# Value matmuls in sets of 256 queries, and expert rows turned on VectorE, in an attention and mixture-of-experts layer

**Profiler page.** One profiled execution on the slowest core, in us unless ns is written; L12 is line 12 of the kernel. 1 busy time (PEld: TensorE's weight loads), 2 busy tenths in 40 slices (PEclk: granted clock), 3 DMA queues, 4 the chain that ended last, 5 costly groups with the idle time before them and its releaser, 6 DMA issues.

```text
span 638.5 us, 15898 instructions
## 1 busy us (share of the span) xinstructions
PE 569.0 (89%) x6404; PEld 210.0 (33%) x6404; DVE 204.3 (32%) x493; ACT 519.3 (81%) x487; POOL 86.0 (13%) x95
## 2 busy tenths in 40 slices
PE   2968987888999999999999999999999999888885
PEld 1431211112333334343443434334334344321213
DVE  6844550202213324333332423334233112100053
ACT  2749789789888888888788888888888798889991
POOL 5100063345000000000000000000000000047600
PEclk9968998799999999999999999999999999999999
DMA  7531051212643132232323232232322310011202
GB/s 233 175 127 67 8 159 53 65 34 80 180 142 107 57 114 88 83 88 72 100 86 84 78 93 89 79 91 54 117 88 83 88 45 10 15 30 50 55 1 68
DMA packets 42333, 53.27 MB, mean 83 GB/s; under 512 B 6748, under 2 KB 31862, under 8 KB 42002
## 3 DMA queue, kind: packets, MB, share of 16 engines
q1 hardware_dynamic: 39762, 47.73, 25.4%
q0 software_dynamic: 2048, 4.20, 2.3%
q10 hardware_dynamic: 448, 0.30, 0.2%
HBM read 38.55 MB, written 13.63 MB: 82 GB/s over the span
## 4 chain that ended last, share of the span: by engine, by line
PE 56%; ACT 19%; issue 16%; DVE 3%; DMA 3%; SPq 2%; ACTq 0%; DVEq 0%
PE ps L1302 23%; ACT big L671 16%; PE ps L1283 15%; PE ps L1218 5%; PE ps L1228 5%; ACT cs L663 2%; PE ps L1111 2%; PE ps L1205 1%; PE ps L1309 1%; PE ps L1319 1%; DMA acc<-in_L_attn_x 1%; DMA qk_parts<-store 1%; DVE store L757 1%; PE ps L1258 1%; PE ps L1096 1%
## 5 line engine op out<-in xcount | busy, mean ns | idle before, releaser
L671 ACT ACTIVATE big<-ps 128x1536 f32<-128x1536 f32 (+1 forms) x410 | 480.7, 1247 | 83.8 <-PE ps L1283 83.3
L1302 PE MATMUL ps<-big,vh 128*32 128x512 f32 x2048 | 279.0, 606 | 0.0
L1283 PE MATMUL ps<-qa,ka 49*128 49x512 f16 x896 | 164.5, 390 | 39.8 <-ACT big L671 33.7
L1283 PEld LDWEIGHTS ps<-qa,ka 49*128 49x128 f16 x896 | 38.9, 94 | 243.1 <-ACT big L671 219.1
L1302 PEld LDWEIGHTS ps<-big,vh 128*32 128x32 f32 x2048 | 65.7, 110 | 55.5 <-issue 46.1
L978 DVE TENSOR_REDUCE m<-ps 128x1 f32<-128x512 f32 x64 | 44.3, 692 | 87.0 <-PE ps L1319 87.0
L1218 PE MATMUL ps<-xgT,store 128*32 128x128 f32 x1716 | 66.8, 277 | 0.4 <-DMA store<-in_L_ffn_w 0.4
L554 POOL COPY vh<-vaug 128x144 f32 x16 | 6.6, 411 | 418.5 <-PE ps L1302 400.9
L1218 PEld LDWEIGHTS ps<-xgT,store 128*32 128x32 f32 x1716 | 45.8, 109 | 27.9 <-issue 27.2
L925 DVE SCALAR_TENSOR_TENSOR cs<-cs,ps 128x384 f32<-128x384 f32 x39 | 21.6, 554 | 71.1 <-ACT cs L663 71.1
L572 POOL DMA_INDIRECT slots_x<-attnT,slot x32 | 33.7, 1052 | 78.4 <-PE ps L1302 76.6
(11 more groups left out here) (168 smaller groups left out, 240.3 us busy)
## 6 DMA issues: line engine op xcount, KB each, us to landing
store<-in_L_ffn_w SPq DMA_DIRECT2D x39, 352.0 KB, 3.0
store<-in_L_ffn_w SPq DMA_DIRECT2D x39, 192.0 KB, 3.3
qk_parts<-store SPq DMA_DIRECT2D x8, 512.0 KB
qa<-qk_parts SPq DMA_DIRECT2D x27, 128.0 KB
slots_x<-vh SPq DMA_DIRECT2D x5, 512.0 KB, 5.5
cs<-slots_x SPq DMA_DIRECT2D x20, 128.0 KB, 3.2
slots_y<-y SPq DMA_DIRECT2D x19, 128.0 KB, 3.2
ka<-qk_parts SPq DMA_DIRECT2D x31, 64.0 KB, 2.2
```

The source lines that it names most:

```text
L671: nc.scalar.activation(probs[:, prob_of(tiles[0]):prob_of(tiles[-1]) + 1, :], ps[:, bank_of(tiles[0]):bank_of(tiles[-1]) + 1, :], ACT.Exp, ...
L1283: ins = nc.tensor.matmul(ps[:, bank_of(n), :], k[at:at + KQ, P * o:P * o + P], q[at:at + KQ, CW * c:CW * c + CW], start=True, stop=True, t ...
L1302: ins = nc.tensor.matmul(ps[32 * c:32 * c + 32, O_BANKS[p % 2], :], vh[:, p % 2, o + 8 * b, :], probs[:, prob_of(n), :], start=k == 0, sto ...
```

**Starting point.**

| | before |
|---|---|
| median of 3 runs | 641.73 us (638.05 to 641.89) |
| the profiled execution's own time | 640.59 us |
| its span in the trace | 638.5 us |
| TensorE matmuls busy | 569.0 us, 89% |
| TensorE weight loads busy (overlap the matmuls) | 210.0 us, 33% |
| ScalarE busy | 519.3 us, 81% |
| VectorE busy | 204.3 us, 32% |
| GpSimd busy | 86.0 us, 13% |
| mean granted TensorE clock | 0.979 |
| DMA packets | 42,333 |

**Task.**

```python
xn = _layernorm(x)
scores = einsum('bhid,bhjd->bhij', q, k) / sqrt(D) * cos_mat     # q, k, v from xn; S = 2048, H = 16, D = 8
w = softmax(scores);  w = (w + roll(w, 1, axis=-1)) / sqrt(2)
attn = einsum('bhij,bhjd->bhid', w, v) -> (S, 128) @ Wo
# experts: 2 of 8 for each token, F = 352
a, g = split(x_rep @ w1[e].T);  he = silu(a) * g @ w2[e].T
x = x + attn + combined
```

**Modification.** A set of value matmuls is cut into two halves of 256 queries each, except the first set of a head, which stays whole. The rounds take halves so that two rounds have five. The last max job of a round goes between its two score groups instead of behind them. Two tiles of expert rows take six rounds instead of seven. The turn of expert rows leaves TensorE: four DMAs for each pair of tiles bring in 32-by-32 blocks (128-byte pieces) in turned block order, and VectorE transposes within the blocks, straight from SBUF. The first half of the shift rows is stored before the waits for the operand scratch. The gather of the results starts at set 200, one a set, instead of 224, two a set.

```diff
+HALVES = 2
+HW = CW // HALVES
-ROUNDS_A_PAIR = 7
+ROUNDS_A_PAIR = 6
-GATHER_AT = 224
-GATHERS_A_QUAD = 2
+GATHER_AT = 200
 def rounds():
-            w, j, taken = 0, 0, [0, 0]
+            done, j, taken = 0, 0, [0, 0]
             for r in range(ROUNDS + 1):
+                w = done // HALVES
...
-                quads = range(w, min(RING * r, SCORE_TILES) // NC)
-                w = quads.stop
-                yield r, jobs, quads
+                ready = min(RING * r, SCORE_TILES) // NC * HALVES
+                even = (RING * HALVES * r - NC) // NC
+                pieces = range(done, max(ready if r == ROUNDS else min(ready, even), done))
+                done = pieces.stop
+                yield r, jobs, pieces
...
 def load_rows(k):
-                    sp.wait_ge(xgT_ps, 2 * k - 2)
+                    sp.wait_ge(xgT_ready, 2 * k - 2)
                 half = k % 2
-                sp.dma_start(xg[:, 2 * half:2 * half + 2, :], tiles_x[:, 2 * k:2 * k + 2, :]).then_inc(xg_ld[half], 16)
+                for j in range(4):
+                    sp.dma_start(xg[32 * j:32 * j + 32, 2 * half:2 * half + 2, :].rearrange("s a (i d) -> s (a i) d", d=32),
+                                 slots_x[2 * P * k:2 * P * k + 2 * P, 32 * j:32 * j + 32].rearrange("(a s) d -> s a d", s=32)
+                                 ).then_inc(xg_ld[half], 16)
...
+            store_shifts(0)
             sp.wait_ge(scratch_wr, 4 * 16)
             sp.wait_ge(rows_ready, 1)
             sp.wait_ge(order_ready, 1)
             h = sp.value_load(head_order[0:1, 0:1], min_val=0, max_val=H - 1)
             load_operands(sp, h, qa[0], ka[:, 0, :], 0, aug_ld[0])
-            store_shifts(0)
...
 def rows_out(m):
-                dve.wait_ge(xgT_ps, m + 1)
+                dve.wait_ge(xg_ld[m // 2 % 2], (m // 4 + 1) * 4 * 16)
                 after(dve, g_ready, m - 1)
-                nc.vector.tensor_copy(xgT[:, m % 2, :], ps[:, SIDE_BANK, 0:P]).then_inc(xgT_ready, 1)
+                nc.vector.transpose(xgT[:, m % 2, :], xg[:, m % 4, :]).then_inc(xgT_ready, 1)
...
-            def turn_rows(m):
...
-                for c in range(0, DM, 32):
-                    ins = nc.tensor.matmul(ps[c:c + 32, SIDE_BANK, 0:P], xg[:, m % 4, c:c + 32], ident[:], start=True, stop=True,
-                                           tile_position=(0, c))
...
-            def weighted_values(w):
+            def weighted_values(u):
+                w, half = u // HALVES, u % HALVES
...
+                cols = slice(HW * half, HW * half + HW)
+                if half == 0:
+                    pe.wait_ge(exp_done, groups_for(tiles[-1] + 1))
...
+                if k == 0 and half == 0:
+                    return
+                if k == 0:
+                    cols = slice(0, CW)
                 for n in tiles:
                     _, o, c, b = tile_at(n)
-                    ins = nc.tensor.matmul(ps[32 * c:32 * c + 32, O_BANKS[p % 2], :], vh[:, p % 2, o + 8 * b, :],
-                                           probs[:, prob_of(n), :], start=k == 0, stop=k == QUADS - 1, tile_position=(0, 32 * c))
-                ins.then_inc(pv_done, 1)
+                    ins = nc.tensor.matmul(ps[32 * c:32 * c + 32, O_BANKS[p % 2], cols], vh[:, p % 2, o + 8 * b, :],
+                                           probs[:, prob_of(n), cols], start=k == 0, stop=u == QUADS * HALVES * (p + 1) - 1, tile_position=(0, 32 * c))
+                ins.then_inc(pv_done, HALVES if k == 0 else 1)
...
                 for g in groups_of_round(r):
                     scores(g)
-                for job in jobs[-1:]:
-                    max_job(*job)
+                    if g == 2 * r:
+                        for job in jobs[-1:]:
+                            max_job(*job)
...
-                for w in quads:
-                    weighted_values(w)
-                    between(w)
+                for u in pieces:
+                    weighted_values(u)
+                    if u % HALVES == HALVES - 1:
+                        between(u // HALVES)
```

More of the change, by code:

```diff
@@ L249, in build @@
         xg_ld, y_wr = ([sem(f"{n}{half}") for half in range(2)] for n in ("xg_ld", "y_wr"))
-        xgT_ps, xgT_ready, a_ready, g_ready, gate_ready, a_taken = (
-            sem(n) for n in ("xgT_ps", "xgT_ready", "a_ready", "g_ready", "gate_ready", "a_taken"))
+        xgT_ready, a_ready, g_ready, gate_ready, a_taken = (
+            sem(n) for n in ("xgT_ready", "a_ready", "g_ready", "gate_ready", "a_taken"))
         hidT_ready, y_ready, y_copied, gather_ld, y_added = (
@@ L344, in rounds, with quads_in @@
                     j += 1
-                quads = range(w, min(RING * r, SCORE_TILES) // NC)
-                w = quads.stop
-                yield r, jobs, quads
+                ready = min(RING * r, SCORE_TILES) // NC * HALVES
[3 more added lines that the diff above has]
+                yield r, jobs, pieces
+        def quads_in(pieces):
+            return [u // HALVES for u in pieces if u % HALVES == HALVES - 1]
         def groups_of_round(r):
@@ L577, in _ @@
                 if i < 2 * NT:
-                    pool.wait_ge(pv_done, w)
+                    pool.wait_ge(pv_done, w * HALVES)
                     scatter_rows(i)
@@ L583, in _ @@
                 if w % QUADS == 0 and w // QUADS + 1 < H:
-                    pool.wait_ge(pv_done, w)
+                    pool.wait_ge(pv_done, w * HALVES)
                     head_values(w // QUADS + 1)
-                j = GATHERS_A_QUAD * (w - GATHER_AT)
+                j = w - GATHER_AT
                 if j == 0:
@@ L592, in _ @@
                 if 0 <= j < 2 * NT:
-                    pool.wait_ge(pv_done, w)
-                    for k in range(GATHERS_A_QUAD):
-                        gather_result(j + k)
+                    pool.wait_ge(pv_done, w * HALVES)
+                    gather_result(j)
         @block.scalar
@@ L669, in weights @@
                 if tiles[-1] >= PROBS:
-                    act.wait_ge(pv_done, quads_for(tiles[-1] - PROBS + 1))
+                    act.wait_ge(pv_done, quads_for(tiles[-1] - PROBS + 1) * HALVES)
                 nc.scalar.activation(probs[:, prob_of(tiles[0]):prob_of(tiles[-1]) + 1, :],
@@ L958, in copy_out @@
             def copy_out(p):
-                dve.wait_ge(pv_done, QUADS * (p + 1))
+                dve.wait_ge(pv_done, QUADS * (p + 1) * HALVES)
                 after(dve, ot_ready, p)
@@ L985, in make_exact_shift @@
                                         ALU.mult, ALU.add).then_inc(exact_shift_ready, 1)
-            for r, jobs, quads in rounds():
+            for r, jobs, pieces in rounds():
                 m, step = expert_step(r)
@@ L1006, in _ @@
                     take_g(m)
-                for w in quads:
+                for w in quads_in(pieces):
                     p, k = w // QUADS, w % QUADS
@@ L1194, in _, with widen @@
                 mix_tokens(t)
-            def turn_rows(m):
-                pe.wait_ge(xg_ld[m // 2 % 2], m // 4 * 16 + 16)
-                after(pe, xgT_ready, m)
+            def widen(m, b, ready):
                 if m == 0:
@@ L1202, in turn_rows @@
                     pe.wait_ge(slot_ready, 1)
-                after(pe, hidT_ready, m)
-                for c in range(0, DM, 32):
-                    ins = nc.tensor.matmul(ps[c:c + 32, SIDE_BANK, 0:P], xg[:, m % 4, c:c + 32], ident[:], start=True, stop=True,
-                                           tile_position=(0, c))
-                ins.then_inc(xgT_ps, 1)
-            def widen(m, b, ready):
                 pe.wait_ge(staged_ld[m % STAGES], (m // STAGES + 1) * 32)
                 pe.wait_ge(xgT_ready, m + 1)
+                after(pe, hidT_ready, m)
                 after(pe, y_copied, m)
@@ L1236, in expert_work @@
                         result(m - 1)
-                    if m < TILES:
-                        turn_rows(m)
                 elif step == 1 and m < TILES:
@@ L1285, in scores @@
                 ins.then_inc(score_ready, 1)
-            def weighted_values(w):
+            def weighted_values(u):
+                w, half = u // HALVES, u % HALVES
                 p, k = w // QUADS, w % QUADS
                 tiles = tiles_of_quad(w)
-                pe.wait_ge(exp_done, groups_for(tiles[-1] + 1))
-                if k == 0 and p == 1:
+                cols = slice(HW * half, HW * half + HW)
+                if half == 0:
+                    pe.wait_ge(exp_done, groups_for(tiles[-1] + 1))
+                if u == QUADS * HALVES:
                     pe.wait_ge(rot_ready, 16)
-                if k == 0:
+                if k == 0 and half == 0:
                     pe.wait_ge(vh_ready, p + 1)
```

**Effect.** The edit saved 2.1% of the run time.

The changed kernel takes 627.01 us (median of 10 runs, 625.66 to 630.01) against 641.24 us for the kernel before (10 runs, 638.05 to 642.21), a ratio of 0.979 with a 95% interval of 0.9767 to 0.9812: 14 us faster. The profiled execution took 629.24 us, at the slow end of these, and its span is 627.2 us.

A forecast was written before the change was run, and what follows sets the result against it. It took TensorE to bound the rounds with expert work, and the loop between exponentials and scores to bound the others. 641.7 - 15.7 - 7 - 4 - 1 + 4 = 618 us, range 606 to 636.

The forecast's parts named there:

- the max jobs: Max job between a round's two score groups: it falls into a wait of TensorE; no size given.
- the turn: Expert rounds: taking the turn of rows off TensorE saves 0.40 us a tile, about 15.7 us for 39 tiles, all on the path.
- the sets: Even sets remove part of two waits: 7 of 20 us in expert rounds, 4 of 10 us in plain rounds.
- the six rounds: Six rounds a pair instead of seven remove no work; they move 20 rounds out of the expert stretch.
- The row load: Row DMAs in 128-byte pieces, four times as many, issued six rounds (17 us) ahead; a danger only if their 3.2 us exceed that.
- the slower case: Row loads outlast their lead, some 2 us wait for each of 20 pairs; halves cost 10 ns a pass (20 us): 655 us.
- the extra passes: Halved value matmuls: 2,048 more matmul passes with their weight loads, estimated at 2 ns each, cost 4 us.
- The earlier shift row: Storing the shift row earlier is worth 1 us.

**Why the prediction was right in direction and 9 us too low.**

The prediction was 618 us, in a range of 606 to 636; the kernel takes 627.0, from 641.2. The gain of 14 us is a gain of about 23 in several small parts, of which the new place of the max jobs is the largest, less some 8 us lost in one hole where the expert work starts: there TensorE stood 4.56 us for a load and ran at a lower clock after it. With the expert steps moved from round 41 to round 44 the hole is gone and the kernel takes 618.4 us, 8.6 less; by the traces, rounds 41 to 181 become 7.4 us shorter. That this equals the forecast is chance, and so in part is the nearness of 627 to it: of its terms hardly one had the right size, what it took too high (the turn, the sets) being largely made up by what it took at nothing (the max jobs, the six rounds).

- **The row load.** The prediction took the row DMAs to be issued six rounds (17 us) ahead and saw a danger only in their landing late for every pair. They land in time: a pair's four DMAs are issued over 1.9 us, the last lands 3.8 us after the first was issued (median), and no later pair waits. The step that failed is that the first two pairs aren't issued that far ahead: they stand behind the operand DMAs of a head on the same queue, which ends with those at 155.61 us, and behind the scatter of the rows, over at 154.87, and so go out 1.1 us ahead of round 41 (156.8 us). Eight issues instead of two then take 3.78 us of SyncE's queue instead of 0.92, the weights come behind them, TensorE stands 4.56 us and the clock falls. Round 42 takes 10.98 us, 2.97 before. The lead alone is not the cause: before, the rows went out 2.3 us ahead of round 41, and TensorE waited 0.43 us; with the value matmuls in whole sets again the lead was 2.3 us too, and with eight issues TensorE waited 3.43 us. Issuing the weights ahead of the rows didn't help (629.2 us, the wait is then for the rows); more time did. This is the main reason why the change brought 14 us and not 23. The sum for the slower case was also wrong: 614 us without the passes, 40 for the waits and 20 for the passes make 674, not 655.
- **The turn, taken as 0.40 us for each of 39 tiles, 15.7 us.** With the turn put back on TensorE the rounds from 44 to 161 were 4.8 us longer, 0.12 us a tile. The term was mis-sized in two ways. Its 0.40 us is a busy time, and a chain of matmuls is pipelined: by start times it held up what follows by 0.21 us. And only 22 of the 39 turns lengthened their rounds, by about 0.2 us each. That the others ran where TensorE would have waited is shown in part only: its idle time in rounds 60 to 161 was 7.9 us with the turn and 9.3 without. As the hole shrinks to 9.7 us for rounds 41 to 44 when each pair's rows come by one DMA, the kernel with the turn on TensorE takes 626.7 us: on balance the move to VectorE brought nothing.
- **Evener sets, taken as 11 us in two terms, less 4 us for the extra passes.** With whole sets put back the kernel took 628.4 us; rounds 60 to 161 took 2.850 us each against 2.843, and rounds 25 to 41, without expert work, 39.6 us against 38.5. Where TensorE is busy nearly all the time, it hardly matters which round its work falls into. No run shows the 4 us for the passes (1,920 more, not 2,048, as a head's first set stays whole): a third group of eight half passes adds 0.43 us (1.50 us for 24, 1.07 for 16), half of what a second whole set adds before (1.92 us for 16 passes, 1.06 for 8).
- **The max job, named as falling into a wait of TensorE and not priced.** It is the largest single part: with the jobs behind both score groups again the kernel took 633.2 us, 6.2 more, about 0.1 us for each of 64 jobs; rounds without a job didn't change. The mechanism was right: in one round, with the job between the groups it was 0.97 us from a round's first score to its expert work, with the job behind them 1.12.
- **Six rounds to a pair, taken as moving work only.** With seven rounds and the later gather again it took 630.3 us, 3.3 more, of which 2.7 lie in rounds 44 to 181. Most of the 8.2 us by which rounds 161 to 181 became shorter is work moved forward, as the prediction said; a little is not. The gather's place was not put back by itself.
- **The earlier shift row, taken as 1 us.** It was not tested. The first exponential starts at 43.8 us in the one trace before, and in seven traces with it at 40.8 to 41.8 us six times and at 44.5 once, in the trace of the change itself: a spread wider than the term.

In rounds 41 to 181 these parts nearly close the account: 4.8 (turn) + 6.7 (max jobs) + 2.7 (six rounds) + 1.2 (halves: 0.9 and 0.3) = 15.4 us, and without the hole the stretch is 16.4 us shorter than before (389.2 against 405.6). Outside it, rounds 24 to 41 are 3.9 us shorter after than before. Of these the halves gave 1.1 us, in rounds 25 to 41. The other 2.7 lie in round 24, which took 5.56 us at a granted clock of 0.50 before and 2.82 us at 1.00 after. They can't be put down to the change: in two of the other kernels with halves, the one with the weights first and the one with seven rounds, round 24 takes 4.4 us, and in three 2.82.

The granted clock is at 0.81 between 157 and 175 us in the change, a mixture of the two levels 1.2 and 2.4 GHz, and at 1.00 in the same 18 us with the later start. TensorE's matmuls are busy there 12.83 us and 16.95 us. The Trainium skill, on the page "TensorE: Matmul & The Clock Gate", section "What's actually happening", says that the throttled state is the default and that activity releases it; the trace agrees, for the clock fell to the lower level while TensorE stood (0.50 from 162.7 to 169.4 us) and rose after its matmuls ran again. The wait and the lower clock together cost 7.4 us in rounds 41 to 44 (15.6 against 8.2 before).

**What to carry to other kernels.**

Price a matmul that you take out of a dense chain by the start times of its neighbours with and without it, not by its busy time; here that halves it, and the run with the matmul put back found still less. Evening out work between rounds pays only where the bounding engine waits, and here it waited for little: the halves gave 2.3 us in rounds 25 to 181, where 11 were forecast. Small jobs put into such waits paid more than any other part, 6.7 us. And where a load is split into more DMAs, look at its first use: the steady state has its lead, the start may have none, and issue time on one queue delays all that is queued behind it, here by 2.9 us (3.78 against 0.92).

**What the runs showed of the hardware.**

A row DMA of 32 KB in 128-byte pieces took 0.47 us to issue on SyncE (3.78 us for eight), as much as one of 128 KB in 512-byte pieces (0.92 us for two): the issue did not go by the bytes. Both kinds are of 256 pieces, so whether it goes by the DMA or by its pieces is not shown. One small DMA landed in 2.5 us, where the larger one took 3.2 before; but a pair of tiles needs four of them, and from the first issue to the last landing that is 3.8 us (medians), 0.5 us more. The Trainium skill, on the page "DMA: Bandwidth & Descriptors", section "Specifications", asks for at least 512 bytes for the full rate; no run here was bound by that rate, so none shows it.

A 128-by-128 f32 transpose on VectorE within 32-by-32 blocks, with the blocks already put in turned order by the DMA, took 0.30 us (mean of 39), as long as the copy from PSUM that it replaced (0.29 us).
